# Attention and FFN block on eight cores: query and key stacks copied within SBUF head by head, weight loads issued from ScalarE's queue

## The diff under test

The two DRAM tensors `qk_dram` and their semaphores go. For each item SyncE issues 12 copies from SBUF to SBUF (4 heads x 2 pieces of the high part, then 4 heads x 1 piece of the low part) in place of two writes to DRAM and three reads. GpSimd may overwrite `qk_parts` when the item before has been stacked, where it waited for the writes to DRAM. The loads of `w_qk`, `w_v` and `w_out` are issued by ScalarE: the first half of `w_v` and the first three of `w_qk` ahead of all its work, each further `w_qk` right behind the ScalarE operation that empties the projection, the second half of `w_v` in one go ahead of the third such operation, and the eight pieces of `w_out` one per head.

```diff
-STACK = (16 * (PASSES + 1), 16 * PASSES)
+STACK = (16 * (HPG * PASSES + 1), 16 * HPG * PASSES)
+HI_PIECES = ((0, 2), (0, 1))
+LO_PIECE = (1, 2)
...
         @block.sync
...
-                wait(sp, stacked[s][b], STACK[s] * (g // 2))
-                sp.wait_ge(qk_hi_ready[s], g + 1)
-                sp.dma_start(qk_dram[s][b][:, 0, :], qk_parts[s][:, 0, :].bitcast(F32)).then_inc(hi_spilled[s][b], 16)
-                sp.wait_ge(qk_lo_ready[s], g + 1)
-                sp.dma_start(qk_dram[s][b][:, 1, :], qk_parts[s][:, 1, :].bitcast(F32)).then_inc(lo_spilled[s][b], 16)
+                dst, parts = (q_stack, k_stack)[s][b], qk_parts[s]
 
                 wait(sp, scores_done, SLOTS * HPG * (g - 1))
...
-                for part, pieces in enumerate(((((0, 2), (1,)), ((0, 1), (2,)))[s])):
-                    sp.wait_ge((hi_spilled, lo_spilled)[part][s][b], 16 * (g // 2 + 1))
-                    for piece in pieces:
-                        sp.dma_start(dst[HD * piece:HD * piece + HD, :, :].bitcast(F32),
-                                     qk_dram[s][b][:, part, :].rearrange("(h d) t -> d h t", d=HD)).then_inc(stacked[s][b], 16)
+                sp.wait_ge(qk_hi_ready[s], g + 1)
+                for h in range(HPG):
+                    for piece in HI_PIECES[s]:
+                        sp.dma_start(dst[HD * piece:HD * piece + HD, h, :].bitcast(F32),
+                                     parts[HD * h:HD * h + HD, 0, :].bitcast(F32)).then_inc(stacked[s][b], 16)
+                sp.wait_ge(qk_lo_ready[s], g + 1)
+                piece = LO_PIECE[s]
+                for h in range(HPG):
+                    sp.dma_start(dst[HD * piece:HD * piece + HD, h, :].bitcast(F32),
+                                 parts[HD * h:HD * h + HD, 1, :].bitcast(F32)).then_inc(stacked[s][b], 16)
...
         @block.scalar
+            def load_wqk(n):
+                act.dma_start(w_raw[n % RING][:], w_qk[n // 2, n % 2]).then_inc(w_loaded[n % RING], 16)
+
+            def load_wv(half):
+                for k in range(KC // 2):
+                    act.dma_start(wv_raw[:, 2 * k:2 * k + 2, :], w_v[half, :, 2 * k:2 * k + 2, :]).then_inc(wv_loaded[k], 16)
...
                 nc.scalar.activation(qk_f[s][:], proj_bank[s][:, 0:w], ACT.Identity, bias=bias_qk[:, col:col + 1],
                                      scale=-SCALE if s == 0 else 1.0).then_inc(qk_out, 1)
+                if item + RING < 2 * GROUPS:
+
+                    load_wqk(item + RING)
+
+            load_wv(0)
+            for n in range(RING):
+                load_wqk(n)
...
             for item in range(2):
                 queries_keys_out(item)
             values_high(0, TT - 1)
+            load_wv(1)
             queries_keys_out(2)
...
+                c = m - (V2_FIRST + TT * VP // V2_STEP)
+                if 0 <= c < KC:
+
+                    act.dma_start(wo_raw[:, c, :], w_out[:, c, :]).then_inc(wo_loaded[c], 16)
...
         @block.gpsimd
                 if g:
-                    pool.wait_ge(hi_spilled[s][(g - 1) % 2], 16 * ((g - 1) // 2 + 1))
-                    pool.wait_ge(lo_spilled[s][(g - 1) % 2], 16 * ((g - 1) // 2 + 1))
+                    pool.wait_ge(stacked[s][(g - 1) % 2], STACK[s] * ((g - 1) // 2 + 1))
```

More of the change, by code:

```diff
@@ L77, in build @@
     q_rows_dram = nc.dram_tensor("q_rows_dram", [GROUPS, 2, HPG * QW], F32, kind="Internal").ap()
-    qk_dram = [[nc.dram_tensor(f"qk_dram{s}_{b}", [P, 2, w], F32, kind="Internal").ap() for b in range(2)]
-               for s, w in enumerate((QW, SEQ))]
     k_rows_dram = nc.dram_tensor("k_rows_dram", [2, HPG * SEQ], F32, kind="Internal").ap()
@@ L205, in build @@
         qk_lo_ready = [sem(f"qk_lo_ready{s}") for s in range(2)]
-        hi_spilled = [[sem(f"hi_spilled{s}_{n}") for n in range(2)] for s in range(2)]
-        lo_spilled = [[sem(f"lo_spilled{s}_{n}") for n in range(2)] for s in range(2)]
         stacked = [[sem(f"stacked{s}_{n}") for n in range(2)] for s in range(2)]
@@ L254, in _ @@
         def _(sp):
[L255 to L264, removed]
             def stack(item):
@@ L270, in stack @@
                 b = g % 2
-                wait(sp, stacked[s][b], STACK[s] * (g // 2))
-                sp.wait_ge(qk_hi_ready[s], g + 1)
-                sp.dma_start(qk_dram[s][b][:, 0, :], qk_parts[s][:, 0, :].bitcast(F32)).then_inc(hi_spilled[s][b], 16)
-                sp.wait_ge(qk_lo_ready[s], g + 1)
-                sp.dma_start(qk_dram[s][b][:, 1, :], qk_parts[s][:, 1, :].bitcast(F32)).then_inc(lo_spilled[s][b], 16)
+                dst, parts = (q_stack, k_stack)[s][b], qk_parts[s]
                 wait(sp, scores_done, SLOTS * HPG * (g - 1))
                 if s == 0:
-                    sp.dma_start(q_stack[b][3 * HD:3 * HD + 2, :, :].rearrange("p h t -> p (h t)").bitcast(F32),
+                    sp.dma_start(dst[3 * HD:3 * HD + 2, :, :].rearrange("p h t -> p (h t)").bitcast(F32),
                                  q_rows_dram[g]).then_inc(stacked[s][b], 16)
-                dst = (q_stack, k_stack)[s][b]
-                for part, pieces in enumerate(((((0, 2), (1,)), ((0, 1), (2,)))[s])):
-                    sp.wait_ge((hi_spilled, lo_spilled)[part][s][b], 16 * (g // 2 + 1))
-                    for piece in pieces:
-                        sp.dma_start(dst[HD * piece:HD * piece + HD, :, :].bitcast(F32),
-                                     qk_dram[s][b][:, part, :].rearrange("(h d) t -> d h t", d=HD)).then_inc(stacked[s][b], 16)
+                sp.wait_ge(qk_hi_ready[s], g + 1)
[8 more added lines that the diff above has]
+                                 parts[HD * h:HD * h + HD, 1, :].bitcast(F32)).then_inc(stacked[s][b], 16)
             for n in range(OH):
@@ L291, in _ @@
             sp.dma_start(ident[:], ident_in).then_inc(ident_loaded, 16)
-            load_wv(0, 0, KC // 4)
             for t in range(1, TT):
                 sp.dma_start(x_in[t][:], x[t * P:(t + 1) * P, :]).then_inc(x_loaded[t - 1], 16)
[L295 to L298, removed]
             sp.dma_start(bias_qk[:], b_qk).then_inc(c_in, 16)
@@ L310, in _ @@
             for item in range(RING):
-                if item == RING - 1:
-                    load_wv(1, 0, KC // 4)
-                load_wqk(item + RING)
                 stack(item)
@@ L320, in _ @@
                     stack(item)
[L321 to L329, removed]
                 if m == VHEADS + 2:
```

## The computation

```python
# x: (4, 512, 1024), 32 heads of 32, w_qkv (3072, 1024), int32 FFN weights (2752 hidden)
def attn(x):
    qkv = einsum('bsd,od->bso', x, w_qkv) + b_qkv
    q, k, v = split(qkv, 3, axis=-1)                 # each to (B, S, 32, 32)
    scores = einsum('bqhd,bkhd->bhqk', q, k) / sqrt(32)
    scores = scores + slopes[:, None] * positions    # ALiBi
    scores = where(causal, scores, -1e9)
    out = einsum('bhqk,bkhd->bqhd', softmax(scores), v)
    return einsum('bsd,od->bso', out, w_out) + b_out

def ffn(x):
    g = einsum('th,ih->ti', x, w_gate) * s_gate
    u = einsum('th,ih->ti', x, w_up) * s_up
    return einsum('ti,hi->th', silu(g) * u, w_down) * s_down

x = x + layernorm(attn(layernorm(x)))
x = x + layernorm(ffn(layernorm(x)))
```

## The kernel as it stood

| what | value |
|---|---|
| time, median of 3 runs | 395.21 us (394.59 to 395.24) |
| span of the profiled execution, slowest core (core 6) | 395.5 us |
| spans of all cores | 383.9 to 395.5 us |
| TensorE matmul busy | 351.5 us, 89% of the span |
| VectorE, ScalarE, GpSimd busy | 257.7, 208.0, 128.0 us |
| chain that ended last | PE 64%, DVE 10%, DMA 8%, issue 8% |
| HBM read, written | 64.38 MB, 7.42 MB |
| stretch 0 to 20 us | PE busy 8.31 us |
| stretch 36 to 57 us | PE busy 18.99 of 21 us |
| stretch 57 to 76.5 us | PE busy 14.10 of 19.5 us |
| stretch 76.5 to 156 us | PE busy 79.45 of 79.5 us |
| stretch 156 to 176 us | PE busy 18.10 of 20 us |
| stretch 176 to 191.5 us | PE busy 9.89 of 15.5 us |

### Profiler output for the unedited kernel

The page is one execution under the profiler, slowest core; times in us unless marked ns, Lnnn a source line. Parts: engine busy times, 40 slices in busy tenths (PEclk is TensorE's granted clock), DMA queues, the critical chain, the costliest instruction groups (busy, mean ns, idle before and its releaser), DMA issues.

```text
span 395.5 us, 6128 instructions; the slowest of 8 cores (383.9 to 395.5 us)
## 1 busy us (share of the span) xinstructions
PE 351.5 (89%) x2148; PEld 307.3 (78%) x2148; DVE 257.7 (65%) x473; ACT 208.0 (53%) x359; POOL 128.0 (32%) x111
## 2 busy tenths in 40 slices
PE   1699979499999999897699979799999999999980
PEld 1488869388898889786577858599999999999950
DVE  4694026448557567868368767999977777777353
ACT  1532025436464566666377846468676567654311
POOL 0738647165455353558274700400000000000002
PEclk9999999889999999999699999989999999999995
DMA  6930775846426364776759050999999788610003
GB/s 171 353 121 2 191 190 206 228 133 186 123 63 193 102 165 147 204 206 194 240 158 304 29 161 0 283 319 338 342 340 348 287 302 291 232 32 2 1 0 110
DMA packets 27131, 72.15 MB, mean 182 GB/s; under 512 B 5477, under 2 KB 10741, under 8 KB 24406
## 3 DMA queue, kind: packets, MB, share of 16 engines
q1 hardware_dynamic: 27098, 71.73, 58.3%
HBM read 64.38 MB, written 7.42 MB: 182 GB/s over the span
## 4 chain that ended last, share of the span: by engine, by line
PE 64%; DVE 10%; DMA 8%; issue 8%; ACT 4%; POOL 3%; SPq 1%; DVEq 0%; ACTq 0%; POOLq 0%
PE bank L608 22%; PE bank L630 10%; PE bank L433 10%; PE bank L409 9%; PE bank L555 5%; DMA w_raw<-in_w_qk 3%; PE bank L534 3%; DVE probs L955 3%; PE bank L479 2%; DMA wv_raw<-in_w_v 2%; ACT pt_hi L722 2%; PE bank L526 2%; DVE bn L840 2%; DMA qk_dram<-qk_parts 1%; DMA k_stack<-qk_dram 1%
## 5 line engine op out<-in xcount | busy, mean ns | idle before, releaser
L977 DVE TENSOR_TENSOR pt_lo<-bank,pt_hi 128x256 fp32r<-128x256 f32 x64 | 35.6, 558 | 39.5 <-ACT pt_hi L722 38.3
L1101 POOL TENSOR_TENSOR rstd<-var_eps,neg_half 128x1 f32<-128x1 f32 x10 | 5.5, 549 | 158.5 <-DVE var_eps L843 158.5
L715 ACT ACTIVATE probs<-probs,neg_max 128x256 f32<-128x256 f32 x64 | 38.1, 613 | 28.3 <-DVE neg_max L955 26.4
L921 DVE TENSOR_REDUCE w_max<-gu_raw 128x1 f32<-128x1024 int32 (+1 forms) x44 | 51.9, 1184 | 0.0
L608 PE MATMUL bank<-yt_hi,gu_hi 128*128 128x256 f32 (+1 forms) x352 | 50.1, 286 | 0.7 <-ACT yt_hi L751 0.7
L608 PE MATMUL bank<-yt_lo,gu_hi 128*128 128x256 f32 (+1 forms) x352 | 50.1, 286 | 0.0
L608 PEld LDWEIGHTS bank<-yt_hi,gu_hi 128*128 128x128 f32 (+1 forms) x352 | 47.1, 192 | 2.5 <-ACT yt_hi L751 0.9
L955 DVE CUSTOM_DVE_ANT_0 probs<-bank,mask 128x256 f32<-128x256 f32 x64 | 33.1, 551 | 23.3 <-PE bank L526 22.1
L608 PEld LDWEIGHTS bank<-yt_lo,gu_hi 128*128 128x128 f32 (+1 forms) x352 | 46.0, 193 | 0.0
L739 ACT ACTIVATE gu_hi<-gu_raw 128x1024 fp32r<-128x1024 int32 (+1 forms) x44 | 44.9, 1029 | 0.0
L1130 POOL TENSOR_TENSOR w_lo<-w_raw,w_hi 128x1024 fp32r<-128x1024 f32 x16 | 39.3, 2457 | 1.3
(11 more groups left out here) (96 smaller groups left out, 720.7 us busy)
## 6 DMA issues: line engine op xcount, KB each, us to landing
gu_raw<-in_w_gu SPq DMA_DIRECT2D x21, 1024.0 KB, 9.9
wd_raw<-in_w_down SPq DMA_DIRECT2D x21, 512.0 KB, 11.0
w_raw<-in_w_qk SPq DMA_DIRECT2D x16, 512.0 KB, 6.5
k_stack<-qk_dram SPq DMA_DIRECT2D x24, 256.0 KB, 5.6
wv_raw<-in_w_v SPq DMA_DIRECT2D x8, 512.0 KB, 8.7
qk_dram<-qk_parts SPq DMA_DIRECT2D x16, 256.0 KB, 2.6
wo_raw<-in_w_out SPq DMA_DIRECT2D x8, 512.0 KB, 7.7
q_stack<-qk_dram SPq DMA_DIRECT2D x24, 128.0 KB
```

The source lines that it names most:

```text
L715: nc.scalar.activation(pr, pr, ACT.Exp, bias=neg_max[:, m % 2, i:i + 1], scale=-1.0).then_inc(exp_done, 1)
L921: nc.vector.tensor_reduce(top, src, AX.XY if w < 2 else AX.X, ALU.max, apply_absolute_value=True).then_inc(seen, 1)
L977: nc.vector.tensor_tensor(pt_lo[n % 2][at], tr_bank[i][:, 0:WIDTH[i]].rearrange("p (j q) -> p j q", q=P), pt_hi[n % 2][at].bitcast(F32), A ...
```

## Measured

Run time went up by 3.4%.

The changed kernel takes 408.46 us (median of 4 runs, 407.89 to 409.33) against 395.23 us before. The ratio is 1.0345, 95% interval 1.0312 to 1.0379: slower by 13 us where 9 us less were forecast. The range of 381 to 392.5 us did not hold it.

A forecast was written before the change was run, and what follows sets the result against it. TensorE was taken to bound most of the attention loop, save 13.5 us of waits for stacks. Gains of 12 us, less 1 to 2 us contention and about 1 us issues and clock, net about 9 us: 386.5 us, between 381 and 392.5.

The forecast's parts named there:

- The sum: Whole kernel: gains of 2 + 4.5 + 4.5 + 1 = 12 us, less contention, issues and clock, net about 9 us.
- The room: Attention loop: TensorE idles 13.5 us ahead of the scores matmul, in four waits all taken to be for late stacks.
- The new way: Stack copies within SBUF: 5.1 us of issues plus 2 to 3 us of landing, about 8 us, against about 10 us.
- the first wait: TensorE's first gap ahead of the scores, at the start of the loop: shrinks by about 2 us.
- the two long waits: Two later TensorE gaps of about 5 us ahead of the scores: vanish nearly whole, 4.5 us each.
- all moved loads: Weight loads no longer standing behind stacks: helps the stretch from 156 to 176 us by perhaps 1 us.
- Contention at the start: Three more weight loads compete with x, and the second half of w_v with the first stacks: costs 1 to 2 us.
- The w_out loads, one piece per head: Not named separately in the prediction; issues on ScalarE plus a falling granted clock cost about 1 us.
- A granted clock that falls when TensorE no longer rests: TensorE's clock falls once its waits go; with issues on ScalarE this costs about 1 us.
- The way to the other side: Twelve copies saturate SyncE's queue or land slowly beside the w_v burst, every group waits: about 400 us; chance of slower 0.09.

## Review

### Why the prediction was wrong

**The main cause.** The change moved bulk weight loads to ScalarE's queue, where they are no longer ordered behind x and behind the query and key stacks, so x and the stacks landed late and TensorE waited for them. With that move alone (the detour through DRAM kept) the kernel took 413.56 us, 1.044 of before; with the copies alone (all loads in their old place) it took 1.0048 of before. Put back one by one into the changed kernel (1.0345), the first loads gave 1.0 points (4 us), the second half of w_v 1.35 points (5.3 us) and w_out 2.2 points (8.6 us): 17.9 us in all, and the kernel then stood at 0.9892 of before. The intervals of the first step overlap a little; it rests also on the first projection, which came back from 43.42 to 35.93 us; the intervals of the other two steps lie apart. In each step the loads changed both their queue and the moment at which they went out, and no run parts these two.

**The sum.** The prediction had 12 us of gain, less 1 us for issues and clock and 1 to 2 us for contention. With only the w_qk tiles from the fourth on moved beside the new copies the kernel gained 4.3 us (0.9892), and the other moved loads cost 17.9 us. So about 16 us of the miss are contention, and some 7 us are the gain.

**The room: TensorE is bound except where it waits for a stack, 13.5 us in all.** Right as a reading. With the copies alone the waits for stacks fell to 6.0 us, and with eight copies in place of twelve (the second copy of the high part left out, its rows zero, so two low products of the scores are missing) none was left, at 385.01 us. The heads between 8 and 16 took 47.1 us in every kernel: nothing there depends on the change.

**The new way: 5.1 us of issues and 2 to 3 us of landing from the high part's arrival.** Mis-sized in the first term. A copy of 32 partitions within SBUF took SyncE 0.61 us to issue, against 0.42 us for a read from DRAM. Twelve are at least 7.4 us, so with the copies alone the way within SBUF took 9.4 us (first key copy issued at 48.44 us, head 0 at 57.83 us), where the write and reads had taken 9.8 us (47.16 to 56.98 us). So the 2 us forecast for the first wait did not come (2.0 us before, 2.2 us with the copies alone), and the two long waits, forecast to shrink by 4.5 us each, fell from 5.05 and 5.25 us to 1.75 and 1.67 us. Most of that was taken back elsewhere: TensorE now waited 3.9 us for GpSimd's splits of w_qk and w_v, and 1.9 us longer for VectorE ahead of the products with the values (6.3 against 4.4 us). The w_qk tiles stood behind the twelve issues: GpSimd idled 27.8 us for them, against 13.2 us before and 3.8 us once they went out from ScalarE. That part of the move is worth 6.2 us, where the prediction had 1 us for all moved loads.

**Contention at the start, 1 to 2 us.** This is the step that failed. It measured 4 us for the first loads and 5.3 us for the w_v burst. The first x tile met seven loads of 512 KB that had stood behind it in one queue, not three more; it came 3.9 us late, and two normalizations that fell beside GpSimd's subtractions by this took 5.04 us in place of 1.00 us. The copies of the first key stack landed in a median of 8.1 us beside the 2.5 MB that ScalarE sent, and in 2.1 us without the burst. The prediction saw an overlap of a few transfers and missed that their order was gone: w_v pieces issued from the same queue right behind the key copies left these at 2.1 us in the median, pieces sent from the other queue in their middle ran beside them. The Trainium skill, DMA: Bandwidth & Descriptors, Issuing engines are not separate DMA queues, says that transfers run on the same 16 DMA engines and interleave, whichever engine started them; the trace agrees, with 301 GB/s and a DMA share of 1.01 while TensorE waited 8.5 us for 768 KB of key copies.

**The w_out loads, one piece per head, stood in the sum only as issues on ScalarE.** Their contention was missed altogether, and it is the largest of the three. With w_out beside the copies TensorE waited 7.25 us ahead of head 20 (the key copies landed in 5.3 us in the median, 9.5 us at most); with w_out behind them it waited 2.47 us (landing 2.3 us).

**A granted clock that falls when TensorE no longer rests, counted with the issues as 1 us.** The sign was wrong. After the 8.5 us wait the granted clock was 0.55 over the next 6 us, and twelve projection matmuls took 4.88 us; with eight copies, at a granted clock of 1.00, the same twelve took 2.9 us (56.63 to 59.54 us). TensorE's busy time rose from 351.5 to 355.2 us in the changed kernel, and was 348.3 and 346.3 us in the two kernels with the shortest waits (w_out and the other early loads put back; eight copies). In these kernels fewer long waits went with a higher granted clock: from 57 to 230 us it was 0.94 in the changed kernel, 0.96 before and 1.00 with eight copies.

**The way to the other side** was named in the prediction (small copies landing slowly beside the w_v burst, 400 us), but only for that burst and with a chance of 0.09.

### What to carry to other kernels

A queue is also an order. Before moving a bulk load to another engine's queue, ask which small, urgent transfer it used to stand behind; move the loads that are needed soon, leave those that have time behind the urgent ones. Price a chain of small DMAs by issue time times count on the issuing engine, taken for that form of transfer, and look at what else stands in that queue.

### What the runs showed of the hardware

- Issue of a 32-partition copy within SBUF: 0.61 us (8 in 4.91 us) to 0.69 us (8 in 5.52 us); of a read from DRAM in the kernel before: 0.42 us.
- Landing of such a copy, median of the twelve of the first key stack: 2.1 us with no burst beside them, 8.1 us beside 2.5 MB of loads on the other queue.
- Two VectorE normalizations of 128x512: 1.00 us alone, 5.04 us beside two GpSimd subtractions with both inputs in SBUF.
- A wait of 8.5 us ahead of a matmul was followed by 6 us at a granted clock of 0.55, and one of 5.05 us by 3.5 us at 0.50.
